# Sixteen routed experts: every token through every expert, or rows grouped by expert in tiles of 256

## The chip, the cores and the metric

The kernel runs on one core of one Trainium2 chip. A core has TensorE (matmuls, accumulating in the eight banks of PSUM), VectorE, ScalarE and Pool (GpSimd) beside it, and SyncE, which here only issues DMAs. The engines run their own instruction streams in order and meet at semaphores. The metric is the device time of one execution, in microseconds.

## The reference, cut to what matters

Two layers, each a cross-attention and a feed-forward part on x (4 x 256 tokens of 512). The change touches the last part only, a router with 16 experts, of which each token uses four, and one shared expert:

```python
# x: 1024 tokens x 512, already layer-normalised; H=512, I=256, E=16, TOPK=4
scores = sigmoid(x @ gate_w.T) + bias
topk_w, topk_idx = top_k(scores, TOPK)
topk_w = topk_w / (sum(topk_w) + 1e-20)
cw = sum(one_hot(topk_idx, E) * topk_w[..., None], axis=1)      # 1024 x 16, four non-zero in a row
g = einsum('th,eih->eti', x, Wg)
u = einsum('th,eih->eti', x, Wu)
z = silu(g) * u
zw = z * cw.T[:, :, None]
out = einsum('eti,ehi->th', zw, Wd)
out = out + silu(x @ Sg.T) * (x @ Su.T) @ Sd.T                  # the shared expert
```

The result is added to x. Which expert gets how many rows is known only at run time; 1024 x 4 = 4096 pairs of token and expert are there in all.

## The kernel before

Tokens stand in tiles of 128 rows: `TOK` = 8 tiles in all, `QT` = 2 in each of the `B` = 4 batches; `KT` = 4 pieces of 128 make up the 512 columns of a row. All matrix products go through `unit_mm` (L881, its matmul L884): each operand is split into a high part, rounded to fp32r, and a low part, the rest; a product is three matmuls (`THREE`: high by high, high by low, low by high). So every weight and every activation has to be split before TensorE takes it: a copy makes the high part, a subtraction the low one.

The kernel goes through the layers in sequence: attention of layer 0 and its feed-forward part, attention of layer 1 (by batch and by group of heads, in a loop on each engine), then the router and the experts. SyncE issues all loads in program order. At its start it loads constants, the first contexts (`load_ctx`, two slots), weights of layer 1's keys and values and of the first feed-forward part, and further contexts as their slots come free.

The last stage. `x_all` holds all tokens in SBUF. VectorE normalises token tiles into `xnat` (L2142), TensorE transposes them (`x_transposes`, L1391), ScalarE and VectorE make the high and low parts `xnT_all`, eight groups of matmuls give the logits, ScalarE's sigmoid (L1716) the scores, VectorE the ranks (`ranks`, `link` L2025; rank instructions at L2037) and from them `cw`, the weight of each expert for each token, with a 17th column of ones for the shared expert.

Then one loop runs on each engine over 17 experts, the shared one last. In an expert:
- SyncE: `load_expert` (L636) brings 128 x 3072 of weights (gate, up and down) into one of two slots `raw_e`, once the slot's last split is done.
- Pool: `split_expert` (L860) copies all 3072 columns for the high part (L864) and subtracts for the low part (L866), in `ew`.
- TensorE: `expert` (L1418): four times 24 matmuls of 512 columns (gate and up for half the tokens and half the inner columns), then eight times 6 for the down projection, one token tile each, into four PSUM banks in turn. That is 96 + 48 = 144 matmuls of 512 columns.
- ScalarE: the silu and the high part of z; VectorE: the product with the up half, the low part of z, and for each token tile `x_all += cw * result` from PSUM (L2186).

After the last expert SyncE writes `x_all` to the output in one DMA.

## Time and profile before

| what | value |
|---|---|
| median of three runs | 3970.92 us (3969.28 to 3971.53) |
| the profiled execution's own time | 3968.55 us |
| its span in the trace | 3966.8 us |
| TensorE busy | 3816.9 us, 96% |
| VectorE, ScalarE, Pool busy | 62%, 51%, 36% |
| DMA over the span | 160.06 MB, mean 40 GB/s |
| TensorE's share of the chain that ended last | 89% |

Times are of one execution, taken by the hardware profiler. A busy share is over the whole span. L with a number is a line of the kernel. In a group of instructions "out<-in" are the program's names, then partitions and elements; "idle before" is the time in which the engine stood idle just before instructions of the group, with the work whose end ended most of it. The chain of waits is followed back from the last instruction to whatever released each step. A window gives what each engine did in one stretch of time, and the TensorE clock that was granted in it, as a share of the full 2.4 GHz.

### The profile page before, as it was taken

Reading aid. Unit: us, or ns where it says so; the run is one execution under the profiler, and the core shown is the slowest. Engines: PE = TensorE matmul, PEld = TensorE weight load, DVE = VectorE, ACT = ScalarE, POOL = GpSimd, SP = SyncE. Lnnn points to the kernel's source line nnn. Section 1 sums busy time; section 2 is a strip of 40 time slices with the busy share of each in tenths; the row PEclk is TensorE's granted clock in tenths of the full one; section 3 lists DMA queues with packets and bytes.
Section 4 is the critical chain, followed back from the end, with each engine's and each line's share of the span. In section 5 each row is a group of like instructions: output and inputs, shape, how many; then the busy total and the mean of one; then the engine's idle time right before and its main releaser. Section 6 shows DMA issues by size and latency. Waiting matters only on the chain.

```text
span 3966.8 us, 76625 instructions
## 1 busy us (share of the span) xinstructions
PE 3816.9 (96%) x24636; PEld 3384.1 (85%) x24636; DVE 2451.3 (62%) x4927; ACT 2028.4 (51%) x4905; POOL 1410.2 (36%) x1766
## 2 busy tenths in 40 slices
PE   7999998999999999999999999999999997899999
PEld 5777775999999999999999999999999996788887
DVE  5666665666666666666666666666666666533333
ACT  4788893555555555555555555565555554111111
POOL 4778895222223422223232222242222222233331
PEclk9999999999999999999999999999999999899999
DMA  4000001110000200001110011011010002111110
GB/s 163 34 1 1 34 1 70 36 40 26 32 26 32 93 27 26 32 26 39 74 38 32 26 34 40 26 71 38 27 47 26 26 32 76 48 48 48 48 48 21
DMA packets 52284, 160.06 MB, mean 40 GB/s; under 512 B 8640, under 2 KB 8640, under 8 KB 52032
## 3 DMA queue, kind: packets, MB, share of 16 engines
q1 hardware_dynamic: 52160, 158.50, 11.2%
q8 instruction: 67, 1.10, 0.1%
q14 instruction: 57, 0.47, 0.0%
HBM read 151.14 MB, written 7.34 MB: 40 GB/s over the span
## 4 chain that ended last, share of the span: by engine, by line
PE 89%; DVE 4%; issue 4%; POOL 1%; ACT 1%; DMA 0%; DVEq 0%; SPq 0%; POOLq 0%; ACTq 0%
PE ps L884 64%; PE ps L1221 9%; PE ps L964 2%; PE ps L1004 2%; PE ps L985 2%; PE ps L1005 2%; PE ps L999 1%; PE ps L1028 1%; PE ps L1323 1%; DVE arena_r L1759 1%; PE ps L1338 1%; PE ps L1142 1%; DVE arena_f L1807 1%; ACT arena_r L1455 1%; PE ps L1018 1%
## 5 line engine op out<-in xcount | busy, mean ns | idle before, releaser
L884 PE MATMUL ps<-arena_r 128*128 128x256 f32 (+4 forms) x17808 | 2942.8, 318 | 27.8 <-DVE arena_r L1759 13.8
L884 PEld LDWEIGHTS ps<-arena_r 128*128 128x128 f32 (+1 forms) x17808 | 2538.7, 187 | 257.4 <-DVE arena_r L1759 23.2
L1455 ACT ACTIVATE arena_r<-ps 128x512 fp32r<-128x512 f32 (+6 forms) x1546 | 703.2, 470 | 701.5 <-PE ps L1221 377.6
L1759 DVE TENSOR_TENSOR arena_r<-ps,arena_r 128x512 fp32r<-128x512 f32 (+5 forms) x1470 | 751.8, 524 | 481.0 <-ACT arena_r L1455 472.9
L1807 DVE CUSTOM_DVE_ANT_0 arena_f<-ps,arena_f 128x801 f32<-128x801 f32 (+1 forms) x512 | 523.2, 1022 | 260.0 <-PE ps L884 237.6
L1221 PE MATMUL ps<-arena_f 128*128 128x128 f32 (+1 forms) x3328 | 505.5, 274 | 39.8 <-DVE arena_r L1759 21.2
L692 POOL CAST arena_r<-arena_f 128x512 fp32r<-128x512 f32 x196 | 120.9, 617 | 1124.5 <-PE ps L884 966.9
L1589 ACT ACTIVATE arena_f<-arena_f 128x1601 f32<-128x1601 f32 x256 | 418.0, 1633 | 129.5 <-DVE arena_f L1811 129.3
L1221 PEld LDWEIGHTS ps<-arena_f 128*128 128x128 f32 (+1 forms) x3328 | 378.9, 140 | 59.4 <-DVE arena_r L1759 30.8
L1833 DVE TENSOR_REDUCE arena_f<-ps 128x1 f32<-128x800 f32 (+1 forms) x256 | 252.2, 990 | 157.8 <-PE ps L964 154.7
L722 POOL TENSOR_TENSOR arena_r<-arena_f,arena_r 128x512 fp32r<-128x512 f32 x235 | 299.1, 1288 | 72.4 <-ACT arena_r L1455 71.9
L1455 ACT ACTIVATE arena_r<-arena_f 128x512 fp32r<-128x512 f32 (+1 forms) x559 | 297.6, 532 | 4.2 <-DVE arena_f L2170 4.2
L1642 ACT ACTIVATE arena_f<-ps 128x128 f32<-128x128 f32 (+1 forms) x416 | 115.5, 278 | 320.4 <-PE ps L884 309.6
L1730 ACT ACTIVATE arena_f<-ps 128x512 f32<-128x512 f32 x68 | 40.5, 597 | 466.9 <-PE ps L884 454.7
L1928 DVE SCALAR_TENSOR_TENSOR arena_f<-ps,arena_f 128x512 f32<-128x512 f32 x256 | 189.6, 748 | 85.4 <-PE ps L884 85.4
L802 POOL TENSOR_TENSOR arena_f<-arena_f 128x1 f32<-128x1 f32 (+1 forms) x416 | 224.9, 541 | 34.9 <-POOL arena_f L799 0.4
L2170 DVE TENSOR_TENSOR arena_f<-arena_f,ps 128x512 f32<-128x512 f32 x68 | 46.6, 687 | 302.3 <-ACT arena_f L1730 302.3
L695 POOL TENSOR_TENSOR arena_r<-arena_f,arena_r 128x512 fp32r<-128x512 f32 x196 | 216.1, 1102 | 15.7
L799 POOL TENSOR_SCALAR arena_f<-arena_f 128x1 f32<-128x1 f32 (+1 forms) x416 | 79.1, 190 | 372.8 <-ACT arena_f L1642 370.0
L985 PE MATMUL ps<-arena_r 128*128 128x512 f32 (+1 forms) x416 | 191.5, 461 | 1.4 <-ACT arena_r L1455 0.9
L1496 ACT ACTIVATE arena_f<-ps 128x512 f32<-128x512 f32 (+1 forms) x278 | 164.9, 596 | 43.9 <-PE ps L985 42.2
L864 POOL CAST arena_r<-arena_f 128x3072 fp32r<-128x3072 f32 x17 | 47.0, 2762 | 373.7 <-PE ps L884 373.7
(134 smaller groups left out, 3402.9 us busy)
## 6 DMA issues: line engine op xcount, KB each, us to landing
arena_f<-in_wq SPq DMA_DIRECT2D x66, 512.0 KB, 3.5
arena_f<-in_wo SPq DMA_DIRECT2D x64, 512.0 KB, 3.5
spare<-in_ctx_t SPq DMA_DIRECT2D x32, 800.5 KB, 8.6
arena_f<-in_wg SPq DMA_DIRECT2D x17, 512.0 KB, 3.5
arena_f<-in_wu SPq DMA_DIRECT2D x17, 512.0 KB, 4.4
arena_f<-in_wd SPq DMA_DIRECT2D x17, 512.0 KB, 5.6
arena_f<-in_wk SPq DMA_DIRECT2D x33, 256.0 KB, 3.6
arena_f<-in_wv SPq DMA_DIRECT2D x33, 256.0 KB, 2.6
```

Of the source, the lines that this page charges most:

```text
L695: return pool.tensor_tensor(dsts[1], src, raw(dsts[0]), ALU.subtract)
L722: pool.tensor_tensor(p_lo[i % 4], p_f[k % RING0], raw(p_hi[i % 4]), ALU.subtract).then_inc(pool_l0, 1)
L802: pool.tensor_tensor(rk[0:n, t:t + 1], mid[0:n, 0:1], half_exp[0:n, 0:1], ALU.pow).then_inc(pool_rk, 1)
L884: ins = pe.matmul(dst, left[a], right[c], start=start and n == 0, stop=stop and n == len(parts) - 1)
L985: pe.matmul(ps[0:n, T[k % 2], :], k0[p // PAIRS % 2][:, t * P:t * P + n], q0[p % 4], start=True, stop=True).then_inc(pe_st, 1)
L1221: ins = pe.transpose(ps[0:n, plan.bank(("T", s)), c:c + P], probs[:, j % 2, q, t * P:t * P + n], ident)
L1455: return act.activation(dst, src, ACT.Copy, **kw)
L1589: act.activation(probs[:, j % 2, q, 0:NK], probs[:, j % 2, q, 0:NK], ACT.Exp, bias=negmax[:, j % 2, q:q + 1], accum_out=rowsum[:, j % GRP, ...
L1759: return dve.tensor_tensor(dst, src, raw(hi), ALU.subtract)
L1807: dve.tensor_tensor_reduce(dst, s_half(h, w), mask_sb[:, q, k0_:k0_ + w], 1.0, first, ALU.add, ALU.max, acc).then_inc(dve_s, 1)
L1833: dve.tensor_reduce(mneg[:, p % 2, n % 8:n % 8 + 1], s_half(h, HALVES[h][1]), AX_X, ALU.max, negate=True).then_inc(dve_mq, 1)
L1928: dve.scalar_tensor_tensor(out=cols, in0=ps[:, bank, :], scalar=rinv[:, j % 2, q:q + 1], in1=cols, op0=ALU.mult, op1=ALU.add).then_inc(dve ...
```

## The change

Only the last stage's arithmetic is arranged anew, with what it needs at the start of the program.

Each (token, expert) pair gets a place: expert e owns 1024 consecutive rows of a DRAM array `xs_d`, and the pairs of an expert stand there from its first row on, in the order of the tokens. A row is 529 numbers (`ROW`): the 512 of the normalised token, the token's number, the 16 weights. A tile is 256 such rows of one expert (`S` = 256 columns of its transposed form). However the pairs fall, 31 tiles (`TILES`) hold them all; tiles that are not needed point to a spare tile.

- At the start of the program Pool makes one row of zeros with a token number beyond 1024, and SyncE writes it to all 66 x 256 rows of `xs_d` (33 DMAs, 35.8 MB), so that places no pair takes are harmless. SyncE waits for these writes before the loads behind them in its program.
- VectorE normalises straight into `xrow`, ranks as before, and TensorE turns the chosen pairs (`sel`) into counts by two matmuls (`positions`: a triangle of ones and all ones). VectorE makes from these the place of each pair (`slot_i`) and a table of expert and place for each of the 31 tiles.
- Pool issues 32 indirect DMAs, one for each token tile and choice, that scatter 128 rows each into `xs_d`.
- The shared expert runs first, densely, as in the kernel before (96 + 48 matmuls of 512 columns), and is added to `x_all`; SyncE copies `x_all` to a DRAM array `acc_d`.
- For each tile SyncE reads the expert and the place from the table into registers and loads that expert's weights and the tile's rows. TensorE (a tile): `up` 24 matmuls of 256 columns, eight transposes of the next tile's rows, `up` 24 more, `down` of the tile before, 12 matmuls of 512 columns. The copies for the high parts of the weights go to ScalarE, in pieces of 512 columns; the low parts of gate and up are Pool's, those of down VectorE's.
- ScalarE multiplies each result row by its weight (`weighted_rows`), and Pool adds 128 rows at a time to `acc_d` by an indirect accumulating DMA (`accumulate`), two for each tile. Each waits until the one before has landed, since a token may stand in both.
- At the end SyncE copies `acc_d` to the output, DRAM to DRAM.

The loops over experts are gone: the tiles are written out one after the other on every engine. The semaphores `dma_ctx1` and `dma_xall` are merged into `dma_ctx` and `dma_x`, with counts moved to fit.

```diff
+CAP = TOK // QT
+TILES = (TOK * P * TOPK + E1 * (QT * P - 1)) // (QT * P)
+SPARE_TILE = E1 * CAP
+ROW = D + 1 + E1
+SHARED = 4
...
+        xs_d = nc.dram_tensor("xs_d", (SPARE_TILE + 2, QT, P, ROW), F32, kind="Internal").ap()
+        acc_d = nc.dram_tensor("acc_d", (TOK * P + P, D), F32, kind="Internal").ap()
...
             load_ctx(1)
+            sp.wait_ge(pool_fill, 2)
+            rows_all = xs_d.rearrange("r q p c -> p (r q) c")
+            fills = (SPARE_TILE + 2) * QT // 4
+            for i in range(fills):
+                sp.dma_start(rows_all[:, 4 * i:4 * i + 4, :], strided(fill, 0, (0, 4), (1, ROW))).then_inc(dma_fill, 16)
+            sp.dma_start(acc_d[TOK * P:], x[0, 0]).then_inc(dma_fill, 16)
+            sp.wait_ge(dma_fill, 16 * (fills + 1))
             sp.dma_start(kv_part(1), wk[0]).then_inc(dma_raw[1], 16)
...
+            def load_gu(e, s):
                 n = KT * INNER
+                sp.dma_start(raw_e[s % 2][:, 0:n], wg[e]).then_inc(dma_wgu[s % 2], 16)
+                sp.dma_start(raw_e[s % 2][:, n:2 * n], wu[e]).then_inc(dma_wgu[s % 2], 16)
...
+            def load_rows(j):
+                r = sp.value_load(table[0:1, 1, j:j + 1].bitcast(I32), min_val=0, max_val=SPARE_TILE)
+                sp.dma_start(xg[j % 2], xs_d.rearrange("r q p c -> r p q c")[r]).then_inc(dma_xg[j % 2], 16)
...
+            load_gu(E1, 0)
+            load_d(E1, 0)
+            sp.wait_ge(dve_tab, 2)
+            e = expert_of(0)
+            load_gu(e, 1)
+            load_d(e, 1)
+            sp.wait_ge(dma_sc, 16 * TOK * TOPK)
+            load_rows(0)
+            load_rows(1)
+            e = expert_of(1)
+            sp.wait_ge(pool_wl, 4)
+            load_gu(e, 2)
+            sp.wait_ge(dve_wl, 2)
+            load_d(e, 2)
+            sp.wait_ge(dve_dn, TOK + DN0)
+            sp.dma_start(acc_d[0:TOK * P].rearrange("(t p) d -> p t d", p=P), x_all).then_inc(dma_init, 16)
+            for j in range(2, TILES):
+                s = j + 1
+                e = expert_of(j)
+                sp.wait_ge(pe_mx, TOK + 2 * (j - 1))
+                sp.wait_ge(dve_wt, j - 1)
+                load_rows(j)
+                sp.wait_ge(pool_wl, 4 * (s - 1))
+                load_gu(e, s)
+                sp.wait_ge(dve_wl, 2 * (s - 1))
+                load_d(e, s)
+            sp.wait_ge(dma_acc, 16 * QT * TILES)
+            sp.dma_start(out.rearrange("b t p d -> (b t p) d"), acc_d[0:TOK * P]).then_inc(dma_out, 16)
             sp.wait_ge(dma_out, 16)
...
+            pool.memset(fill, 0.0).then_inc(pool_fill, 1)
+            pool.wait_ge(pool_fill, 1)
+            pool.iota(fill[:, D:D + 1], pattern=[[0, 1]], base=TOK * P, channel_multiplier=1,
...
-            def split_expert(e, slot, loads, tmp_n):
-
...
-                pool.tensor_copy(ew[slot][0], raw_e[slot]).then_inc(pool_tmp, 1)
-                pool.wait_ge(pool_tmp, tmp_n)
-                pool.tensor_tensor(ew[slot][1], raw_e[slot], raw(ew[slot][0]),
-                                   ALU.subtract).then_inc(pool_split, 1)
...
+            def gu_lows(s, pieces):
+
+                for i in pieces:
+                    cols = slice(512 * i, 512 * i + 512)
+                    pool.wait_ge(act_whg, 4 * s + i + 1)
+                    pool.tensor_tensor(ew[s % 2][1][:, cols], raw_e[s % 2][:, cols], raw(ew[s % 2][0][:, cols]),
+                                       ALU.subtract).then_inc(pool_wl, 1)
...
+            def accumulate(j, q):
+
+                n = QT * j + q
+                pool.wait_ge(act_ev, n + 1)
+                if n:
+                    pool.wait_ge(dma_acc, 16 * n)
+                else:
+                    pool.wait_ge(dma_init, 16)
+                pool.indirect_dma_start(
+                    out=acc_d, out_offset=bass.IndirectOffsetOnAxis(ap=id_tile[:, j % 4, q:q + 1].bitcast(U32), axis=0),
+                    in_=y_sb[j % 2][:, q, :], in_offset=None, compute_op=ALU.add).then_inc(dma_acc, 16)
+
+            gu_lows(0, range(4))
+            pool.wait_ge(dve_cw, 1)
+            pool.wait_ge(dve_slot, 1)
+            xs_rows = xs_d.rearrange("r q p c -> (r q p) c")
+            for t in range(TOK):
+                for k in range(TOPK):
+                    pool.indirect_dma_start(
+                        out=xs_rows, out_offset=bass.IndirectOffsetOnAxis(ap=slot_i[:, t, k:k + 1].bitcast(U32), axis=0),
+                        in_=xrow[:, t, :], in_offset=None).then_inc(dma_sc, 16)
+            gu_lows(1, range(4))
+            for j in range(TILES):
+                for q in range(QT):
+                    if j >= 2:
+                        accumulate(j - 2, q)
+                    if j + 1 < TILES:
+                        gu_lows(j + 2, range(2 * q, 2 * q + 2))
+            for j in range(TILES - 2, TILES):
+                for q in range(QT):
+                    accumulate(j, q)
...
-            def expert(e, buf):
-
-                pe.wait_ge(pool_split, base + 1 + e)
-                for c in range(2):
...
+            def positions():
+
...
+                for i, left in enumerate((tri128, ones)):
+                    ins = pe.matmul(ps[:, U, i * P:(i + 1) * P], left, sel.rearrange("p t e -> p (t e)"), start=True,
...
+            def rows_transposed(j):
+
+                pe.wait_ge(dma_xg[j % 2], 16 * (j // 2 + 1))
...
+            def up(j, it):
+
+                pe.wait_ge(pool_wl, 4 * (j + 2))
+                pe.wait_ge(dve_xlo, TOK + 2 * (j + 1))
+                if j >= 2:
+                    pe.wait_ge(dve_z, SHARED + Z0 + 2 * (j - 2) + it + 1)
+                for which in range(2):
+                    w = [gu_w((j + 1) % 2, part, which) for part in range(2)]
...
+            def down(j):
+
+                pe.wait_ge(dve_zl, SHARED + Z0 + 2 * (j + 1))
...
+                    if j:
+                        pe.wait_ge(act_ev, QT * (j - 1) + q + 1)
...
+            pe.wait_ge(act_lg, 1)
+            pe.wait_ge(pool_wl, 4)
+            shared_up(0)
+            shared_up(1)
+            positions()
+            shared_up(2)
+            shared_up(3)
+            pe.wait_ge(dve_wl, 2)
+            for t in range(TOK):
+                shared_down(t)
+            pe.wait_ge(dve_z, 4 + Z0)
+            rows_transposed(0)
+            for j in range(TILES):
+                up(j, 0)
+                if j + 1 < TILES:
+                    rows_transposed(j + 1)
+                up(j, 1)
+                if j:
+                    down(j - 1)
+            down(TILES - 1)
...
+            def gu_highs(s):
+
+                for i in range(4):
+                    cols = slice(512 * i, 512 * i + 512)
...
+                    copy(ew[s % 2][0][:, cols], raw_e[s % 2][:, cols]).then_inc(act_whg, 1)
...
+            def weighted_rows(j):
+
+                act.wait_ge(dve_wt, j + 1)
+                if j == 0:
+                    act.wait_ge(dma_init, 16)
+                if j >= 2:
+                    act.wait_ge(dma_acc, 16 * QT * (j - 1))
+                for q in range(QT):
+                    act.wait_ge(pe_dn, TOK + QT * j + q + 1)
+                    copy(y_sb[j % 2][:, q, :], ps[:, 6 + q, :], scale=w_tile[:, j % 4, q:q + 1]).then_inc(act_ev, 1)
+
+            rows_high(0)
+            for j in range(TILES):
+                if j + 1 < TILES:
+                    if j:
+                        act.wait_ge(pe_gu, SHARED + 2 * j)
+                    else:
+                        act.wait_ge(pe_gu, 4)
+                    gu_highs(j + 2)
+                silu_tile(j, 0)
+                if j + 1 < TILES:
+                    rows_high(j + 1)
+                z_high(j, 0)
+                if j:
+                    act.wait_ge(pe_dn, TOK + QT * (j - 1))
+                if j == 1:
+                    act.wait_ge(pe_dn, TOK)
+                d_highs(j + 1)
+                silu_tile(j, 1)
+                z_high(j, 1)
+                if j:
+                    weighted_rows(j - 1)
+            weighted_rows(TILES - 1)
...
-                dve.tensor_scalar(xnat[t % 2], x_all[:, t, :], mv[:, t, 0:1], rstd[:, t:t + 1],
+                dve.tensor_scalar(xrow[:, t, 0:D], x_all[:, t, :], mv[:, t, 0:1], rstd[:, t:t + 1],
...
+            dve.tensor_scalar(sel, rank, float(TOPK), None, ALU.is_lt).then_inc(dve_sel, 1)
+            link(b, dve.scalar_tensor_tensor(out=wraw, in0=rank, scalar=float(TOPK), in1=sc, op0=ALU.is_lt,
...
-            dve.tensor_tensor(cw[:, :, 0:E1], rank, strided(wsum, 0, (1, TOK), (0, E1)),
+            dve.tensor_tensor(xrow[:, :, D + 1:], wraw, strided(wsum, 0, (1, TOK), (0, E1)),
                               ALU.mult).then_inc(dve_cw, 1)
-            dve.wait_ge(dve_cw, 1)
...
+            dve.wait_ge(pe_lg, TOK + 1)
...
+                link(b, dve.tensor_tensor(run[:, t, :], run[:, t - 1, :], totals[:, t - 1, :], ALU.add))
+            link(b, dve.tensor_tensor(slots, run, ps[:, U, 0:P].rearrange("p (t e) -> p t e", e=E1), ALU.add))
...
+                link(b, dve.scalar_tensor_tensor(out=pick_k, in0=rank, scalar=float(k), in1=slots, op0=ALU.is_equal,
+                                                 op1=ALU.mult))
+                link(b, dve.tensor_reduce(strided(slot_k[:, 0, :], k, (TOPK, TOK)), pick_k, AX_X, ALU.add))
+            dve.tensor_copy(slot_i.bitcast(U32), slot_k).then_inc(dve_slot, 1)
...
+            dve.tensor_copy(table[:, 0, :].bitcast(I32), e_of).then_inc(dve_tab, 1)
+            dve.tensor_copy(table[:, 1, :].bitcast(I32), row_of).then_inc(dve_tab, 1)
...
+            for t in range(TOK):
+                dve.wait_ge(pe_dn, t + 1)
+                dve.tensor_tensor(x_all[:, t, :], x_all[:, t, :], ps[:, 4 + t % 4, :], ALU.add).then_inc(dve_dn, 1)
...
+            def rows_weights(j):
+
+                dve.wait_ge(dma_xg[j % 2], 16 * (j // 2 + 1))
...
+                dve.tensor_copy(id_tile[:, j % 4, :].bitcast(U32),
+                                xg[j % 2][:, :, D:D + 1].rearrange("p q c -> p (q c)"))
+                dve.tensor_reduce(w_tile[:, j % 4, :], w_pick, AX_X, ALU.add).then_inc(dve_wt, 1)
...
+            for j in range(TILES):
+                product_tile(j, 0)
+                if j + 1 < TILES:
+                    rows_weights(j + 1)
+                    rows_low(j + 1)
+                z_low_tile(j, 0)
+                d_lows(j + 1)
+                product_tile(j, 1)
+                z_low_tile(j, 1)
```

Pool in an expert pass of the loop before (`arena_f` and `arena_r` are the fp32 and the fp32r half of SBUF, here the raw and the split weights):

```order
L862 ISA [waits pe_dn]
L864 CAST arena_r<-arena_f 128x3072 [waits dma_raw0]
L865 ISA
L866 TENSOR_TENSOR arena_r<-arena_f,arena_r 128x3072 [waits pool_tmp]
L876 REGISTER_ALU
L864 CAST arena_r<-arena_f 128x3072 [waits pe_dn,dma_raw1]
L865 REGISTER_ALU
L866 TENSOR_TENSOR arena_r<-arena_f,arena_r 128x3072 [waits pool_tmp]
L873 REGISTER_ALU
```

Pool now, from the shared expert's low parts into the first tiles (`xs_d` and `acc_d` are the two DRAM arrays, `spare_4232_64` is `xrow`, `spare_32_91` the places, `spare_8_94` the token numbers of a tile):

```order
L972 TENSOR_TENSOR arena_r<-arena_f,arena_r 128x512 [waits act_whg] x4
L993 DMA xs_d<-spare_4232_64,spare_32_91 16896x529 [waits dve_slot,dve_cw]
L993 DMA xs_d<-spare_4232_64,spare_32_91 16896x529 x31
L972 TENSOR_TENSOR arena_r<-arena_f,arena_r 128x512 [waits act_whg] x12
L983 DMA acc_d<-arena_f,spare_8_94 1152x512 [waits dma_init,act_ev]
L972 TENSOR_TENSOR arena_r<-arena_f,arena_r 128x512 [waits act_whg] x2
L983 DMA acc_d<-arena_f,spare_8_94 1152x512 [waits dma_acc,act_ev]
L972 TENSOR_TENSOR arena_r<-arena_f,arena_r 128x512 [waits act_whg] x2
```

Two passes of 3072 columns for each expert are gone; 32 scatters stand behind the shared expert's low parts, and from the third tile on an accumulating DMA stands ahead of each pair of low parts, waiting for ScalarE's rows and for the landing of the one before.

TensorE at the head of an expert before (one wait for Pool's split of the whole expert):

```order
L1425 ISA [waits pool_split]
L884 MATMUL ps<-arena_r 128x512 [waits dve_z]
L884 MATMUL ps<-arena_r 128x512 x23
L1425 REGISTER_ALU
L884 MATMUL ps<-arena_r 128x512 [waits dve_z]
L884 MATMUL ps<-arena_r 128x512 x23
```

TensorE now, one tile and the head of the next (L1010 is the matmul of `unit_mm`, L1582 the transposes):

```order
L1010 MATMUL ps<-arena_r 128x256 [waits dve_z,dve_xlo,pool_wl]
L1010 MATMUL ps<-arena_r 128x256 x23
L1582 MATMUL ps<-arena_f 128x128 [waits dve_xlo,dma_xg1]
L1582 MATMUL ps<-arena_f 128x128 x7
L1010 MATMUL ps<-arena_r 128x256 [waits dve_z,dve_xlo,pool_wl]
L1010 MATMUL ps<-arena_r 128x256 x23
L1010 MATMUL ps<-arena_r 128x512 [waits act_ev,dve_wl,dve_zl]
L1010 MATMUL ps<-arena_r 128x512 x5
L1010 MATMUL ps<-arena_r 128x512 [waits act_ev]
L1010 MATMUL ps<-arena_r 128x512 x5
```

A group of 24 matmuls is half as wide, each tile asks for Pool's low parts and for VectorE's low rows, eight transposes stand between the two groups, and the down projection of the tile before waits for ScalarE's eviction.

## Rows read from the trace of the kernel before

**Rows 1.** The page: busy time, share of the span and instructions of each engine.
```profile
PE 3816.9 (96%) x24636; PEld 3384.1 (85%) x24636; DVE 2451.3 (62%) x4927; ACT 2028.4 (51%) x4905; POOL 1410.2 (36%) x1766
```

**Rows 2.** Chain of waits from 3380 us on: start us, us, what.
```profile
3398.82 0.29 ACT arena_f L1716
...
3399.55 2.29 DVE arena_f L2037
...
3411.38 0.30 DVE arena_f L2157
...
3411.69 0.18 DVE arena_f L2158
...
3414.05 544.30 PE ps L884 x2400
...
3958.49 0.75 DVE arena_f L2186
```

**Rows 3.** Windows: us; busy PE, PEld, DVE, ACT, POOL; granted clock, DMA share, GB/s.
```profile
800.00:900.00 100.00, 98.13 (x730) 92.32 (x729) 68.82 (x152) 55.05 (x136) 22.62 (x41) 1.00 0.10 36
...
3360.00:3366.00 6.00, 0.00 (x0) 0.00 (x0) 3.31 (x13) 0.00 (x0) 2.73 (x3) 0.50 1.02 404
3390.00:3399.00 9.00, 8.79 (x44) 8.68 (x42) 3.02 (x6) 4.71 (x8) 0.00 (x0) 0.50 0.02 5
...
3403.00:3407.00 4.00, 4.00 (x18) 3.22 (x18) 3.93 (x3) 0.00 (x0) 0.00 (x0) 0.98 0.00 0
...
3482.00:3515.00 33.00, 33.00 (x147) 27.36 (x146) 11.07 (x16) 4.58 (x8) 9.57 (x2) 1.00 0.14 51
```

**Rows 4.** Groups by shape from 3380 us: count | busy us, mean ns.
```profile
L884 PE MATMUL ps<-arena_r 128*128 128x512 f32 x2448 | 557.2, 390 | 2.4 <-DVE arena_f L2170 1.6 <-ACT arena_f L1716 0.8
...
L864 POOL CAST arena_r<-arena_f 128x3072 fp32r<-128x3072 f32 x15 | 41.3, 2752 | 373.7 <-PE ps L884 373.7
```

**Rows 5.** TensorE in time order, attention: start us, us, engine line operation, count.
```profile
1522.10 1.03 PE L1338 MATMUL ps<-arena_f 128*128 128x128 f32 x8
...
1522.89 3.09 PE L884 MATMUL ps<-arena_r 128*128 128x256 f32 x24
...
1527.49 1.67 PE L884 MATMUL ps<-arena_r 128*128 128x256 f32 x12
...
1529.02 1.66 PE L884 MATMUL ps<-arena_r 128*128 128x256 f32 x12
```

**Rows 6.** Groups by shape, whole span: count | busy us, mean ns.
```profile
L722 POOL TENSOR_TENSOR arena_r<-arena_f,arena_r 128x512 fp32r<-128x512 f32 x235 | 299.1, 1288 | 72.4 <-ACT arena_r L1455 71.9
...
L1455 ACT ACTIVATE arena_r<-arena_f 128x512 fp32r<-128x512 f32 x303 | 190.5, 629 | 4.2 <-DVE arena_f L2170 4.2
```

**Rows 7.** All engines in time order, router's stretch: start us, us, engine line operation.
```profile
3365.16 9.74 DVE L2142 TENSOR_SCALAR arena_f<-arena_f 128x512 f32<-128x512 f32 x2 [2.46 <-POOL arena_f L717]
3367.90 6.71 POOL L866 TENSOR_TENSOR arena_r<-arena_f,arena_r 128x3072 fp32r<-128x3072 f32 x1
...
3374.79 0.34 SPq L638 DMA_DIRECT2D arena_f<-in_wg  x1
...
3378.30 6.28 DVE L2142 TENSOR_SCALAR arena_f<-arena_f 128x512 f32<-128x512 f32 x1
...
3389.96 0.54 DVE L2142 TENSOR_SCALAR arena_f<-arena_f 128x512 f32<-128x512 f32 x1
```

**Rows 8.** DMA issues: tensors, queue, count, KB each, median us from issue to landing.
```profile
x_mid<-arena_f SPq DMA_DIRECT2D x7, 512.0 KB, 2.8
arena_f<-x_mid SPq DMA_DIRECT2D x7, 512.0 KB, 4.8
...
out_x<-arena_f SPq DMA_DIRECT2D x1, 2048.0 KB, 7.2
```

**Rows 9.** In time order, SyncE's third context load and TensorE's first use of it.
```profile
33.90 1.84 SPq L537 DMA_DIRECT2D spare<-in_ctx_t  x4
...
249.94 1.02 PE L1028 MATMUL ps<-spare,spare 128*128 128x512 f32 x2
```

352 lines of the change are left out of this document (238 added, 114 removed).

## The prediction

> **What bounds the kernel now.** I read the page first, then the chain of waits of the last stage, then its groups by shape, its windows and the order of its instructions. The page gives TensorE 96% of the span, VectorE 62%, the others less [rows 1]; the reader is to see that no other engine is near it. The change touches the last stage, so that stage alone is priced. Its chain [rows 2] starts with the sigmoid of the router (3398.82, 0.29 us), runs through the ranks on VectorE, and from 3414.05 is one piece: 544.30 us of 2400 matmuls of 512 columns, 0.2268 us each, at the full 2.4 GHz (granted clock 1.00 in the expert windows [rows 3]). All the stage's 2448 matmuls stand in one group that waited 2.4 us in all [rows 4]. An expert is 144 matmuls, so 144 x 0.2268 = 32.7 us; 17 of them run, 16 routed and one shared. So TensorE's work is the price of the stage, and everything else hides: Pool's idle time there ends on TensorE, and the loads move 51 GB/s in an expert's window where 404 GB/s were moved at the stage's start [rows 3]. From the end of the sigmoid (3399.1) to the span's end (3966.8) are 567.7 us. The span is 1.75 us short of the profiled execution's 3968.55 us, which is 2.4 us below the median of 3970.92.
>
> **The change part by part.** I count again from the sigmoid.
>
> *Matmuls removed.* 16 x 32.7 = 523 us go. What comes is 31 tiles of 48 matmuls of 256 columns, 12 of 512 and 8 transposes. In the attention a group of 12 such matmuls and a transpose comes every 1.53 us, and 8 transposes take 0.79 us [rows 5], so 256 columns cost (1.53 - 0.10)/12 = 0.119 us. A tile is 48 x 0.119 + 12 x 0.2268 + 0.8 = 9.2 us on TensorE, 31 of them 286 us. If TensorE went on setting the pace, the stage would lose 237 us before its new start and end are paid.
>
> *Other engines in a tile.* ScalarE: six 512-wide weight copies at 0.629, and two copies of rows, two silus, two z copies and two weighted evictions that I estimate at 0.5 each from that row: 7.8 us. VectorE has fewer passes of such widths, about 5 us. Pool: four low parts at 1.288 = 5.2 us [rows 6] and two accumulating scatters. Loads: 1.5 MiB of weights and 0.54 MB of rows, 2.1 MB at 404 GB/s = 5.2 us. Each is under 9.2 us alone; the loads are asked for a tile ahead and have that tile as cover.
>
> *The accumulating scatters.* Here is the new wait. Each scatter waits until the one before has landed, and Pool runs in order: queued behind the waiting scatter are two low parts of the gate and up weights, and behind those the next tile's first matmul, which waits for all four. So Pool's time for a tile is 2 x max(Λ, X + 2.6), Λ being issue to landing of one accumulate and X Pool's time to issue it. ScalarE closes a second loop: it evicts a tile's down projection last and only then copies the next gate and up highs, so from the end of one TensorE tile to the last low part that the next but one waits for are 0.5 + Λ + X + 2.6 us; that is longer than 2Λ only where X is over Λ - 3.1, and over 9.2 where Λ + X is over 6.1. Neither Λ nor X is in the trace: there is no DMA from Pool in it. X: SyncE issues a DMA in 0.34 us [rows 7]; a Pool instruction over 3072 columns takes 2.75 us [rows 4]; I take 1.5, near Pool's own 1.29 us for one 512-wide pass. Λ: from below the 2.8 us of a 512 KB write to DRAM; from above a read and a write one after the other, 4.8 + 2.8 = 7.6 us, since an accumulate reads its destination [rows 8]. I take 5.5: a little above the middle of 5.2, because half of each tile's time the rings also carry loads. That makes a tile 11.0 us (the second loop 10.1) and Pool's chain of 62 scatters 341 us; TensorE then waits 1.8 us a tile.
>
> The Trainium skill, DMA: Bandwidth & Descriptors, section Anatomy of one DMA — SWDGE (gpsimd) path, gives a DMA from this engine about 2.0 us and bytes/436e3; as an estimate that is 2.6 us for 256 KB, and the tile would be TensorE's again, as in the first rival. No run here shows it, and it is not stated for a DMA that adds.
>
> *The new start.* VectorE's ranks take the same five 2.3 us instructions; then come about 25 small ones of 0.18 to 0.30 us [rows 2] up to the list of places: 17.4 us after the sigmoid. Pool then issues 32 scatters, 32X = 48 us. Their last landing (about 3), the register load, the load of the rows (0.5 + 4.8 [rows 7, 8]), transposes, the high and the low copy make 11.5 us to the first tile. The shared expert (32.7 us, which waits for VectorE until about 24 us) ends near 51 us and hides under the scatters' 17.4 + 48 + 11.5 = 77 us; if the scatters were free it would be the bound, so that is what lies underneath. In the wait the clock falls to 1.2 GHz, as it stood in the router's stretch (granted 0.50), and was back 4 us after dense work began [rows 3]: 2 us.
>
> *The router.* VectorE's normalising passes took 9.74 us for two and 6.28 us for one while Pool's 6.71 us pass ran, and 0.54 us without it [rows 7]. Pool's long passes are gone, its short ones (5.2 us and a few number rows) remain: between 0 and 11.5 us gained, I take 8.
>
> *The end.* The output went out in 7.2 us of a 7.5 us tail [rows 2, 8]; now two accumulates and a DRAM to DRAM copy, which I put at 9, follow the last tile.
>
> *The start of the program.* SyncE now writes 35.8 MB of filler and waits for it before its later loads. At 404 GB/s that is 89 us, at the rate of the output (2048 KB in 7.2 us [rows 8], 291 GB/s) 123 us, from about 30 us on. Queued behind it are the weights of a much later stage and the third context load, issued at 33.90 before and first used at 249.94 [rows 9]: 216 us of cover, so nothing. Were that cover gone, each further us of filler would be one of TensorE. Pool's two filler instructions stand ahead of the first variance, on the way to TensorE's first work: about 1 us. The merged semaphores cost nothing: same producers, same counts.
>
> *Sum.* Sigmoid's end 3399.1 - 8 + 1 = 3392. Places 3409.5. Scatters 3457.5. First tile about 3469. First accumulate two ups, half a down and an eviction later, 15 us: 3484. 62 x 5.5 = 341: 3825. Copy out: 3834. Outside the span 1.75: 3836; to the median 2.4: **3838 us**. With both unknowns left open this is 3449 + 32X + 62Λ.
>
> **The rivals.**
> (a) TensorE keeps the pace: Λ under 4.6. For it: a plain 512 KB write lands in 2.8 us. Against it: an accumulate moves more than a write. 3409.5 + 32 (X = 1) + 11.5 + 286 + 8 (the last tile's z parts and eviction) + 7 (two accumulates) + 9 + 4 (outside the span, and to the median) = 3767 us.
> (b) Slower than before: Pool's chain is longer than the dense stage. It decides from 32X + 62Λ = 522, that is Λ = 7.6 at X = 1.5 or 7.1 at X = 2.5. For it: the sum of a read and a write is 7.6, and loads share the rings. Λ = 8 and X = 2.5 give 3449 + 80 + 496 = 4025 us.
> (c) The clock: if TensorE's short work between waits were granted 1.2 GHz throughout, a tile would be 2 x 9.2 = 18.4 us and the time 3409.5 + 48 + 11.5 + 570 + 24 + 4 = 4067 us. Against it: in the attention, with waits every few us, the windows hold 1.00; for it: the router's stretch stayed at 0.50 with TensorE busy 8.79 of 9 us [rows 3]. The Trainium skill, TensorE: Matmul & The Clock Gate, section HAM oscillation — how this bites in real kernels, describes a loop of short work and DMA waits that starts each round at the low clock; that is this rival, and the attention's rows speak against it here.
> (d) The change does not do what it says: if the tiles ran for used experts only, fewer than 31 would run. The loop is written out for all 31, so no chance of its own.
>
> **How the numbers follow.** Forecast (Λ between 4.6 and 7.2): 0.52. (a) 0.24. (b) 0.18. (c) 0.04, and 0.02 for a filler or a stall that I don't see. This kernel's measurements tell 0.2%, 8 us, from no change. Faster: 0.52 + 0.24 less the edge of the forecast, 0.75; within 0.2%: 0.04; slower: 0.21. The range runs from X = 1 and TensorE's pace, 3765, to Λ = 7.7 and X = 2: 3449 + 64 + 477 = 3990.
>
> **What would show it.** Right: in the tiles TensorE is idle 1 to 2 us each, its wait ends on Pool's low part, and Pool's own wait ends on an accumulate's landing; the spacing of accumulates is about 5.5 us; 32 scatters take about 48 us with TensorE idle for some 25 us of them. (a) would show accumulates waiting for ScalarE's eviction. (b) would show 7 us or more between accumulates. (c) would show 0.50 in the tile windows. Wrong altogether would be a TensorE that waits for rows, weights or registers from SyncE, or a third batch that starts late in the first 250 us.

## The result and the profile after

The changed kernel takes 3922.76 us (median; 3921.3 to 3923.82) against 3971.23 us for the kernel before in the same comparison: a ratio of 0.9878, with an interval of 0.9861 to 0.9895. The forecast was 3838 us in a range of 3765 to 3990. The sign was right and the time lay in the range, but the gain is 48 us where 133 were forecast. So the question is where 85 us went.

The page of the kernel after, to be read against [rows 1]:

```profile
PE 3631.3 (93%) x24444; PEld 3261.3 (83%) x24444; DVE 2481.0 (63%) x5052; ACT 2171.3 (55%) x5217; POOL 1542.8 (39%) x1962
...
xs_d<-arena_f SPq DMA_DIRECT2D x33, 1058.0 KB, 16.1
```

TensorE is 186 us less busy than before, and the span is only 46 us shorter (3920.5 against 3966.8). The rest is new idle time. The chain of waits in the last stage, from 3388 us on, with the columns of [rows 2]:

```profile
3391.54 12.95 PE ps L1010 x48
...
3409.53 0.19 DVE spare L2426
...
3450.66 2.89 DMA xs_d<-spare,spare
...
3454.30 3.92 DMA arena_f<-xs_d
...
3462.29 12.62 DMA arena_f<-in_wu
...
3484.00 10.34 DMA acc_d<-arena_f,spare
```

Up to here the forecast holds to the microsecond, partly by luck: places at 3409.7 (forecast 3409.5), the first accumulate at 3484.0 (forecast 3484). From there 62 accumulates were to take 5.5 us each, 341 us. They took 427.8 us: the first starts at 3484.00 and the copy to the output at 3911.84, 6.90 us each. The copy then ends at 3920.5, 8.7 us where 9 were put. So 87 us too many lie between the first accumulate and the copy, and that is the whole miss.

The loop of two tiles, as the chain tells it (short pieces left out):

```profile
3542.04 9.47 DMA acc_d<-arena_f,spare
...
3551.55 0.69 issue
3552.24 1.55 POOL acc_d L983
3553.79 2.53 POOL arena_r L972 x2
...
3556.37 5.49 PE ps L1010 x24
...
3563.43 1.89 DVE arena_r L2014 x3
3565.32 2.51 issue
3567.84 1.28 DVE arena_r L2014 x2
...
3569.82 0.67 ACT arena_f L1639
...
3570.75 9.47 DMA acc_d<-arena_f,spare
```

28.7 us for two tiles, 14.4 each (where the loop runs otherwise, 3694 to 3774, some 13). Of the four landings in two tiles only the long one lies on this chain; from it the chain goes through Pool's low parts, TensorE's matmuls, VectorE's passes and ScalarE's eviction to the next long one. The same stretch in order of time, Pool first, then SyncE, VectorE and TensorE (start, us, engine, line, operation; in brackets the idle time ahead of it and what ended it):

```profile
3542.04 1.55 POOL L983 DMA_INDIRECT acc_d<-arena_f,spare  x1 [2.80 <-ACT arena_f L1639]
...
3552.24 1.55 POOL L983 DMA_INDIRECT acc_d<-arena_f,spare  x1 [6.08 <-DMA acc_d<-arena_f,spare]
...
3558.03 1.55 POOL L983 DMA_INDIRECT acc_d<-arena_f,spare  x1 [1.72 <-DMA acc_d<-arena_f,spare]
...
3563.50 1.55 POOL L983 DMA_INDIRECT acc_d<-arena_f,spare  x1 [1.37 <-DMA acc_d<-arena_f,spare]
3564.53 3.09 POOL L972 TENSOR_TENSOR arena_r<-arena_f,arena_r 128x512 fp32r<-128x512 f32 x2
3570.75 1.55 POOL L983 DMA_INDIRECT acc_d<-arena_f,spare  x1 [3.13 <-ACT arena_f L1639]
...
3542.14 0.38 SPq L711 DMA_DIRECT2D arena_f<-xs_d  x1
3542.72 0.33 SPq L700 DMA_DIRECT2D arena_f<-in_wg  x1
3543.15 0.38 SPq L701 DMA_DIRECT2D arena_f<-in_wu  x1
...
3556.48 0.33 SPq L700 DMA_DIRECT2D arena_f<-in_wg  x1
3556.91 0.38 SPq L701 DMA_DIRECT2D arena_f<-in_wu  x1
...
3547.63 1.62 DVE L2014 TENSOR_TENSOR arena_r<-arena_f,arena_r 128x256 fp32r<-128x256 f32 x3
...
3564.64 4.48 DVE L2014 TENSOR_TENSOR arena_r<-arena_f,arena_r 128x256 fp32r<-128x256 f32 x3
...
3556.37 5.49 PE L1010 MATMUL ps<-arena_r 128*128 128x256 f32 x24 [7.45 <-POOL arena_r L972]
```

And the window of these last 24 matmuls (columns as in [rows 3]):

```profile
3556.37:3561.86 5.49, 5.49 (x25) 5.49 (x26) 0.00 (x0) 0.00 (x0) 3.83 (x3) 0.50 0.87 233
```

Three things stand in these rows. First, the spacings of the accumulates are 10.2, 5.8, 5.5 and 7.2 us: the one at 3542.04 goes out together with the rows and the gate and up weights (1.5 MB issued within 1.1 us of it), and its landing takes 9.5 us where the three after it take 5.1, 4.7 and 4.4. From a landing to Pool's next issue go 0.7 us more. Second, the last spacing ends on ScalarE, not on a landing: ScalarE's eviction stands behind the high part of z, that behind VectorE's product, and that behind three VectorE passes of 4.48 us in all. The same three took 1.62 us at 3547.63, where Pool stood idle; these began while Pool made its two low parts (3564.53 to 3567.6) and went on when these were done. Third, after 7.45 us of waiting TensorE's 24 matmuls took 5.49 us at a granted clock of 0.50, that is 1.2 GHz, where 24 x 0.119 = 2.9 were counted at the full clock.

### The profile page after: what moved, and what is told of

Read it like the earlier page. It is cut to its first block, busy times and chain, and to the rows that moved or that the text cites. A ratio compares the mean times of both kernels' runs of the same rounds, so it can differ in the third digit from the quotient of the medians.

```text
span 3920.5 us, 76837 instructions
## 1 busy us (share of the span) xinstructions
PE 3631.3 (93%) x24444; PEld 3261.3 (83%) x24444; DVE 2481.0 (63%) x5052; ACT 2171.3 (55%) x5217; POOL 1542.8 (39%) x1962
## 4 chain that ended last, share of the span: by engine, by line
PE 78%; DMA 6%; DVE 5%; issue 5%; POOL 3%; ACT 2%; DVEq 0%; POOLq 0%; SPq 0%; ACTq 0%
PE ps L1010 52%; PE ps L1347 9%; DMA acc_d<-arena_f,spare 5%; DVE arena_r L2014 2%; PE ps L1090 2%; PE ps L1130 2%; PE ps L1111 2%; PE ps L1131 2%; PE ps L1125 1%; PE ps L1154 1%; PE ps L1449 1%; POOL xs_d L993 1%; ACT arena_r L1639 1%; PE ps L1268 1%; PE ps L1464 1%
## 5 line engine op out<-in xcount | busy, mean ns | idle before, releaser
L1010 PE MATMUL ps<-arena_r 128*128 128x256 f32 (+3 forms) x17364 | 2732.0, 310 | 139.3 <-POOL arena_r L972 99.4
L1010 PEld LDWEIGHTS ps<-arena_r 128*128 128x128 f32 (+1 forms) x17364 | 2386.4, 190 | 303.6 <-POOL arena_r L972 110.3
L1639 ACT ACTIVATE arena_r<-ps 128x512 fp32r<-128x512 f32 (+6 forms) x1608 | 738.2, 476 | 701.5 <-PE ps L1347 377.0
L2014 DVE TENSOR_TENSOR arena_r<-ps,arena_r 128x512 fp32r<-128x512 f32 (+4 forms) x1532 | 792.3, 530 | 485.7 <-ACT arena_r L1639 474.7
L1639 ACT ACTIVATE arena_r<-arena_f 128x512 fp32r<-128x512 f32 (+1 forms) x749 | 386.8, 539 | 124.7 <-DVE arena_f L2506 84.3
L810 POOL TENSOR_TENSOR arena_r<-arena_f,arena_r 128x512 fp32r<-128x512 f32 x235 | 298.9, 1288 | 72.4 <-ACT arena_r L1639 71.9
L2014 DVE TENSOR_TENSOR arena_r<-arena_f,arena_r 128x256 fp32r<-128x256 f32 (+1 forms) x386 | 226.9, 601 | 15.7 <-ACT arena_r L1639 15.5
L783 POOL TENSOR_TENSOR arena_r<-arena_f,arena_r 128x512 fp32r<-128x512 f32 x196 | 216.1, 1103 | 15.7
L972 POOL TENSOR_TENSOR arena_r<-arena_f,arena_r 128x512 fp32r<-128x512 f32 x128 | 192.1, 1768 | 14.2 <-ACT arena_r L1639 14.2
L1130 PE MATMUL ps<-arena_r 128*128 128x512 f32 x352 | 168.4, 478 | 4.1 <-POOL arena_r L810 3.0
```

Source lines behind the costliest of these rows:

```text
L783: return pool.tensor_tensor(dsts[1], src, raw(dsts[0]), ALU.subtract)
L810: pool.tensor_tensor(p_lo[i % 4], p_f[k % RING0], raw(p_hi[i % 4]), ALU.subtract).then_inc(pool_l0, 1)
L1010: ins = pe.matmul(dst, left[a], right[c], start=start and n == 0, stop=stop and n == len(parts) - 1)
L1130: pe.matmul(ps[:, Y, :], keys, p_hi[i % 4][0:n], start=t == 0, stop=False)
L1639: return act.activation(dst, src, ACT.Copy, **kw)
L2014: return dve.tensor_tensor(dst, src, raw(hi), ALU.subtract)
```

## The experiments

Theory 1 was made of the three. Its rival was that a landing takes as long as it does for a reason of its own, so that nothing else counts. The times without the accumulates, without the weights (alone and with the earlier eviction), with thin low parts and with SyncE's other order are of one run each; the others are medians of four.

**The pace without accumulates.** Pool's scatter replaced by the signal that it would give:

```diff
-                pool.indirect_dma_start(
...
-                    in_=y_sb[j % 2][:, q, :], in_offset=None, compute_op=ALU.add).then_inc(dma_acc, 16)
+                pool.sem_inc(dma_acc, 16)
```

> The accumulating scatters are left out (the output is the shared expert's part and x alone); Pool still waits for ScalarE's rows at the same places. This gives the pace without any landing. Theory 1: 9.2 to 10.5 us a tile, and the last accumulate's wait of 4 us gone: 3484 + 31 x 9.9 + 9 = about 3800 us, TensorE's clock back at 1.00. Rival 2: VectorE held by Pool and the clock keep a tile over 12 us, 3865 us or more.

3763.7 us. The window of this kernel (columns as in [rows 3]):

```profile
3500.00:3740.00 240.00, 240.00 (x1746) 227.47 (x1746) 141.07 (x286) 176.05 (x363) 131.45 (x104) 1.00 0.67 224
```

TensorE is never idle in these 240 us, at the full clock. The chain of this kernel gives a tile 0.88 + 8.50 = 9.4 us, where 9.2 were worked out in the forecast:

```profile
3716.19 0.88 PE ps L1580 x8
3717.06 8.50 PE ps L1008 x60
```

The first rival of the prediction, 3767 us, is this kernel but for the two accumulates in its sum. So the accumulates cost 159 us in all, and without them the loads, VectorE and ScalarE cost nothing in these tiles.

**Loads out of the way.**

```diff
-                sp.dma_start(raw_e[s % 2][:, 0:n], wg[e]).then_inc(dma_wgu[s % 2], 16)
...
+                np_ = P if s < 3 else 1
+                sp.dma_start(raw_e[s % 2][0:np_, 0:n], wg[e][0:np_]).then_inc(dma_wgu[s % 2], 16)
```

(and the same for `wu` and `wd`: from the fourth set on one partition of 128 is loaded)

> From the fourth set of weights on, only one of 128 partitions of the gate, up and down weights is loaded (three packets of 4 KB for each tile in place of 1.5 MB); row loads, accumulates and all waits stay, and the tiles compute with stale weights. Theory 1: the first accumulate of each pair of tiles takes 10.2 us in place of 5.5 because it enters the rings together with 1.5 MB of loads. Then every spacing of accumulates falls to 5.3 to 6 us, two tiles take about 24 us in place of 28.6 or less, and the time falls to 3835 to 3855 us. Rival 2: the landing is long for another reason (its own adding, order on Pool and ScalarE); then the 10 us spacings stay and the time stays above 3905 us.

3871.4 us: 51 us of the 85, less than expected. One loop of two tiles:

```profile
3557.48 1.55 POOL L985 DMA_INDIRECT acc_d<-arena_f,spare  x1 [3.13 <-ACT arena_f L1641]
...
3564.09 2.02 POOL L985 DMA_INDIRECT acc_d<-arena_f,spare  x1 [2.48 <-DMA acc_d<-arena_f,spare]
...
3570.06 1.56 POOL L985 DMA_INDIRECT acc_d<-arena_f,spare  x1 [1.43 <-DMA acc_d<-arena_f,spare]
...
3575.41 1.55 POOL L985 DMA_INDIRECT acc_d<-arena_f,spare  x1 [1.24 <-DMA acc_d<-arena_f,spare]
```

The spacing of 10.2 has become 6.6 (the 0.5 MB of rows still goes out beside it), 6.0 and 5.4 follow, and the wait for ScalarE, 3.13 us here, stays as it was. So the landing is lengthened by the loads, and something else is left.

**The eviction earlier.** ScalarE evicts the down projection ahead of the high part of z:

```diff
+                if j:
+                    weighted_rows(j - 1)
                 z_high(j, 1)
-                if j:
-                    weighted_rows(j - 1)
```

> The changed kernel with one change of order on ScalarE: the two weighted evictions of a tile's down projection stand ahead of the second high part of z in place of behind it. That high part waits for VectorE's product, which waits behind VectorE's low parts, and those stand still while Pool's low passes run: in the trace a VectorE pass of 256 columns that takes 0.42 us took up to 2.9 us. Theory 1 (three costs add up in the loop of two tiles: the landing beside the loads 4.7 us, VectorE held by Pool 2.4 us, the slow clock 2.5 us): the accumulates start 2 to 3 us earlier once in two tiles, 31/2 x 2.4 = 37 us: about 3885 us. Rival 2 (only the landings count, they are a chain without slack): within 8 us of 3923, since the landings would wait for each other instead.

3892.9 us, ratio to before 0.9804 (0.9788 to 0.982): 30 us. Pool's waits for ScalarE over the whole stage fall from 49.8 us to 13.1. The stretch from the first accumulate to the copy is 23 us shorter (404.8 us), and the first accumulate itself starts 5.5 us earlier, at 3478.5.

**Both.**

> Two causes taken away at once: the earlier eviction on ScalarE, and from the fourth set on only one partition of the weights loaded (stale weights compute). Alone they gave 3893 and 3871 us against 3923. Theory 1 (the landing beside the loads and VectorE held by Pool are separate costs of the same loop, and what is left under them is a landing of 5.3 to 5.5 us, 62 times): 3923 - 30 - 51 = 3842 us, spacings between 5.2 and 6.5. Rival 2 (both stand for one cost, a late first accumulate, and only one of them counts): 3865 us or more.

3838.1 us: 51 + 30 = 81 was to be expected from the two, and it is 85. One stretch of its accumulates:

```profile
3554.80 1.55 POOL L985 DMA_INDIRECT acc_d<-arena_f,spare  x1 [3.10 <-DMA acc_d<-arena_f,spare]
...
3560.20 1.56 POOL L985 DMA_INDIRECT acc_d<-arena_f,spare  x1 [1.34 <-DMA acc_d<-arena_f,spare]
...
3565.70 1.55 POOL L985 DMA_INDIRECT acc_d<-arena_f,spare  x1 [1.40 <-DMA acc_d<-arena_f,spare]
```

5.4 and 5.5 us, 5.62 on average over all 62. This is close to the kernel that the prediction described, at the time that it gave, and the time is in part luck: the landings here are 4.87 us on average, not 5.5, and each is followed by 0.7 us until Pool's next issue, which the prediction put at nothing.

**Two accumulators.** One for each half of a tile, so that an accumulate waits for the one two places back, in its own DRAM array (`acc0` is zero for both); the second array starts as zeros and is added to the output at the end:

```diff
-                if n:
-                    pool.wait_ge(dma_acc, 16 * n)
+                if j:
+                    pool.wait_ge(dma_acc[q], acc0[q] + 16 * j)
...
-                    in_=y_sb[j % 2][:, q, :], in_offset=None, compute_op=ALU.add).then_inc(dma_acc, 16)
+                    in_=y_sb[j % 2][:, q, :], in_offset=None, compute_op=ALU.add).then_inc(dma_acc[q], 16)
```

> Two DRAM accumulators in place of one, one for the first and one for the second 128 rows of a tile; an accumulate waits only for the one two places before it, in its own accumulator; the second is added to the output at the end by one more accumulating copy, some 10 us. Theory 1 (the landing of an accumulate, 5.5 alone and 10 beside the loads, stands ahead of the next tile's low parts): Pool's waits for landings nearly vanish, a tile takes 10 to 11 us (9.2 of TensorE's work, some of it at 1.2 GHz), and the time is 3484 + 31 x 10.5 + 10 + 8 + 10, about 3840 us. Rival 2 (TensorE's clock and VectorE held by Pool set the tile, the landing only fills the gap): a tile stays over 12.5 us and the time over 3890 us.

3851.4 us, ratio 0.9701 (0.9685 to 0.9718). No accumulate waits for a landing any more, and still a tile takes 11.5 us and not 9.4. The groups by shape from 3500 to 3740 us (columns as in [rows 4]) of this kernel, and then of the same kernel with Pool's low parts cut to 32 columns:

```profile
L975 POOL TENSOR_TENSOR arena_r<-arena_f,arena_r 128x512 fp32r<-128x512 f32 x84 | 129.7, 1845 | 0.0
...
L2022 DVE TENSOR_TENSOR arena_r<-arena_f,arena_r 128x256 fp32r<-128x256 f32 x42 | 73.8, 1757 | 10.2 <-ACT arena_r L1646 10.2
```

```profile
L977 POOL TENSOR_TENSOR arena_r<-arena_f,arena_r 128x32 fp32r<-128x32 f32 x104 | 56.3, 823 | 0.6 <-ACT arena_r L1648 0.5
...
L2024 DVE TENSOR_TENSOR arena_r<-arena_f,arena_r 128x256 fp32r<-128x256 f32 x52 | 21.9, 421 | 12.6 <-ACT arena_r L1648 12.6
```

> Two accumulators, the eviction where it was, and Pool's low parts from the fourth set on over 32 columns in place of 512 (the rest of them stays stale). Theory 1 (in the kernel with two accumulators a tile takes 11.5 us because VectorE's low parts stand still during Pool's passes, which makes ScalarE's eviction late): VectorE's pass of 256 columns falls from a mean of 1.76 us to 0.42 to 0.5, a tile takes 9.2 to 9.6 us, TensorE waits for next to nothing, and the time is 3851 - 31 x 2.1 = 3787 us. Rival 2 (the two scatters' own 1.55 us of Pool, or memory that the scatters share, hold VectorE): the passes stay over 1.2 us and the time over 3825 us.

3792.0 us, and VectorE's pass of 256 columns goes from 1757 to 421 ns though nothing of it was changed; TensorE is busy 239.84 of 240 us. It is Pool's passes that hold VectorE, not the scatters, which are the same in both. The passes that read PSUM (the rows' low parts) were not held: 0.68 us on average in both. The Trainium skill, SBUF — State Buffer, section Who interferes with whom, states that a VectorE instruction with two SBUF inputs contends with a GpSimd instruction that reads SBUF, and that one with at most one SBUF input does not, outside the modes in which VectorE uses both of its ports. For these two kinds of pass the traces agree (1757 against 421 ns, and 0.68 us). But the normalising passes of [rows 7], one SBUF input and SBUF as target, were held too, so one input alone is not safe; in which mode they ran no row shows.

**Two accumulators and the earlier eviction.**

> Two accumulators and the earlier eviction together. With two accumulators a tile took 11.5 us (spacings of 4.3 and 7.2), and Pool waited for ScalarE's eviction, not for a landing: the eviction started 4 to 5 us after TensorE's last matmul of that tile, behind VectorE's held passes. Theory 1: with the eviction ahead the tile comes down to 9.3 to 10 us, TensorE's clock stays at 1.00: 3851 - 31 x 1.8 = about 3795 us. Rival 2 (Pool's own work of 2 x (1.55 + 3.1) us and the held VectorE set 11 us): stays over 3835 us.

3807.0 us, ratio 0.9588 (0.9572 to 0.9604): faster than both kernels, 163 us under the one before. Most tiles take 9.7 us, 10.0 on average. VectorE is held as much as ever (its pass is at 1796 ns), but TensorE's waits for the low parts over the stage come to 9 us, where they were 38 with two accumulators alone.

**Pool's order.** All four low parts ahead of the tile's two accumulates:

```diff
-                for q in range(QT):
-                    if j >= 2:
-                        accumulate(j - 2, q)
-                    if j + 1 < TILES:
-                        gu_lows(j + 2, range(2 * q, 2 * q + 2))
+                if j + 1 < TILES:
+                    gu_lows(j + 2, range(4))
+                for q in range(QT):
+                    if j >= 2:
+                        accumulate(j - 2, q)
```

> On Pool all four low parts of a tile stand ahead of its two accumulates in place of two behind each. Theory 1: TensorE's wait for the low parts goes; what is left is the chain of 62 landings, three of four at 5.5 and one at 9.7 us, 6.5 on average, 403 us in place of 427: about 3898 us, or less if the loads come to lie elsewhere. Rival 2 (the landings alone already set the pace): within 5 us of 3923.

3951.6 us, 29 us slower than the changed kernel: both theories were wrong. The token numbers and weights of a tile have four buffers, and VectorE, which writes them just ahead of the rows' low parts, now waits for an accumulate four tiles back (VectorE's waits from 3500 to 3740 us, 16 tiles: total, times, longest):

```profile
DVE spare L2487 <- DMA acc_d<-arena_f,spare: 116.7, 16, 8.0
```

With eight buffers (`id_tile` and `w_tile`):

> The low parts ahead of the accumulates once more, now with eight buffers of token numbers and weights in place of four. With four VectorE waited 7 us in each tile for an accumulate four tiles back, and with it the next tile's rows. Theory 1: that wait goes, and what was forecast for the order comes: landings back to back, 6.5 us on average, 3880 to 3900 us. Rival 2 (the landings beside the loads set 10 and 5.4 us in each tile whatever else waits): 15.3 us a tile as measured with four, within 8 us of 3951.

3922.5 us, ratio 0.9872 (0.9847 to 0.9897). The wait is gone, and the gain isn't the expected one. The chain now runs through Pool alone:

```profile
3602.55 6.46 DMA acc_d<-arena_f,spare
...
3609.74 1.55 POOL acc_d L983
3611.29 3.85 POOL arena_r L972 x4
...
3616.47 5.78 DMA acc_d<-arena_f,spare
```

The accumulate at 3609.74 has landed before the four low parts behind it are done, so one spacing in two is Pool's own work, 6.7 us, and the other is a landing beside loads: 6.8 on average, no better than the 6.9 of the changed kernel. Four low parts in a row also hold VectorE through all of them, but that is not on the chain. VectorE and Pool in order of time:

```profile
3610.23 7.57 DVE L2014 TENSOR_TENSOR arena_r<-arena_f,arena_r 128x256 fp32r<-128x256 f32 x3
...
3610.75 5.55 POOL L972 TENSOR_TENSOR arena_r<-arena_f,arena_r 128x512 fp32r<-128x512 f32 x4
```

Three passes that take 1.62 us with Pool idle take 7.57.

**SyncE's order.** Gate and up weights asked for ahead of the rows:

```diff
+                sp.wait_ge(pool_wl, 4 * (s - 1))
+                load_gu(e, s)
                 sp.wait_ge(pe_mx, TOK + 2 * (j - 1))
                 sp.wait_ge(dve_wt, j - 1)
                 load_rows(j)
-                sp.wait_ge(pool_wl, 4 * (s - 1))
-                load_gu(e, s)
```

> The changed kernel with one change of order on SyncE: a tile's gate and up weights are asked for ahead of its rows, as soon as their slot is free, and so not together with the rows. Theory 1 (the first accumulate of a pair lands late because 1.5 MB enter the rings within a microsecond of it): the 1 MB of weights goes out about 3 us earlier, the spacing of 10.2 us shrinks to 7 to 8, and the time to 3875 to 3900 us. Rival 2 (any load in flight delays it the same): within 10 us of 3923.

3916.4 us, 6 less, in a single run. The long spacing shrinks to between 7.8 and 9.1, and now every tile has one (8.1, 5.4, 8.6, 5.4 and so on). Spreading the loads moved the cost. It isn't simply a matter of what is in flight: in the changed kernel the gate and up weights issued at 3556.48 and 3556.91 are under way when the accumulate at 3558.03 goes out, and its spacing is 5.5 us. Which order of rows, weights and accumulate costs what was not separated.

**The clock.** 30 matmuls on data at hand ahead of each tile's wait:

```diff
-                pe.wait_ge(pool_wl, 4 * (j + 2))
...
+                if it == 0 and j >= 1:
+                    for i in range(30):
+                        pe.matmul(ps[:, 2 * (j % 2) + it, 0:S], xt_hl[j % 2][0][:, i % KT, 0:P],
+                                  xt_hl[j % 2][0][:, i % KT, :], start=True, stop=True)
+                pe.wait_ge(pool_wl, 4 * (j + 2))
```

> The changed kernel with 30 more matmuls of 256 columns ahead of each tile's wait for the low parts, on data that is there, into a bank that is written anew behind them: TensorE works 3.6 us of the 7.5 us that it waits once in two tiles. Theory 1 (the slow clock after the wait costs 2.5 us in the loop of two tiles): the clock of the tiles goes from 0.87 to 0.95 or more, and the time falls by up to 31/2 x 2.5 = 39 us, less where the added matmuls stand in the way of a tile that would not wait: 3885 to 3915 us. Rival 2 (the clock costs nothing that the landings don't hide): 3923 us or more, up to 3960 where the added matmuls stand in the way.

3924.6 us, ratio 0.9883 (0.9866 to 0.9899). The windows of the changed kernel and of this one:

```profile
3500.00:3740.00 240.00, 181.34 (x1164) 168.36 (x1163) 115.47 (x187) 115.23 (x238) 140.54 (x102) 0.86 0.72 186
```

```profile
3500.00:3740.00 240.00, 224.72 (x1661) 214.71 (x1660) 128.65 (x187) 116.36 (x238) 141.08 (x102) 0.99 0.72 188
```

The granted clock went from 0.86 to 0.99, and the time did not move. Two things take up what the clock gives back. The 24 matmuls behind the wait at 3610.32 take 3.15 us and not 5.49, and so VectorE's passes for them come to lie beside Pool's:

```profile
3614.24 3.76 DVE L2491 TENSOR_TENSOR spare<-arena_f,spare 128x32 f32<-128x32 f32 x1
...
3619.41 5.28 DVE L2018 TENSOR_TENSOR arena_r<-arena_f,arena_r 128x256 fp32r<-128x256 f32 x3
```

The first takes 0.18 us where Pool is idle, the second 1.62. And the added matmuls themselves come to stand on the chain in tiles that would not have waited:

```profile
3649.74 3.59 PE ps L1593 x30
```

From 3484 to 3907 us they make up 6.5% of the chain, 27 us. So this run does not show whether the slow clock has a cost of its own; that part of theory 1 stays open. What the other runs show is that it comes with the waits: 1.00 without accumulates, 0.99 with both causes taken away.

## Why the prediction missed

*Right.* Where the bound goes: Pool's wait for a landing, and TensorE's wait for the low parts queued behind it (99.4 of TensorE's idle microseconds in the stage end there). X was put at 1.5 and is 1.55. TensorE's tile was put at 9.2 and is 9.4. The 5.5 us for each accumulate were right for one without a burst, by luck: Λ is there about 4.7 us from issue to landing, and the 0.7 us from a landing to Pool's next issue, which the sum put at nothing, fill it up to 5.4.

*Wrong: the term 62Λ.* The step that failed is "I take 5.5: a little above the middle of 5.2, because half of each tile's time the rings also carry loads". That spreads the loads evenly. They come as a burst, rows, gate and up within a microsecond, and in the loop of two tiles that burst starts with an accumulate, so one landing in four meets all of it: 9.5 us where it is about 4.7 alone; 11 of the 62 took 8.8 us or more. A bound was at hand: [rows 3] has 404 GB/s for the rings, at which the 1.59 MB of three loads are 3.9 us more, where 4.8 were measured. All 62 landings together take 366 us, 5.9 each; with 45 us from landings to the next issue and 17 us beyond that, nearly all of them waits for ScalarE, they are the 428. Worth 51 us by the run without the loads. That the prediction's second loop, 0.5 + Λ + X + 2.6, comes to 14.2 with Λ = 9.5, near the measured 14.4 a tile, is chance: only one landing in four takes 9.5, and the loop that was measured takes two tiles and runs through VectorE, which that formula leaves out.

*Wrong: "VectorE has fewer passes of such widths, about 5 us. Each is under 9.2 us alone".* They are not alone. [rows 7] had the price: two normalising passes at 9.74 us beside Pool's pass, one at 0.54 without. The prediction used this row to credit the router with 8 us, and didn't apply it to the tiles, where Pool makes four low parts beside VectorE's own. It moved the eviction, and with it the accumulates: 30 us by the run with the earlier eviction.

*Errors that cancelled, ahead of the first accumulate.* The router gained 12.5 us, not 8 (from the last write of x, at 3351.05 before and 3355.90 after, to the sigmoid's end, 3399.1 and 3391.4). The program up to that write lost 4.85 us, not 1: 2.3 by the first use of a context (23.3 against 21.0 us), the rest later, and not traced further. A scatter takes Pool 1.26 us, not 1.5, 40 us for 32; the first tile's matmuls start at 3461.8, not 3469. Against that, 22 us and not 15 go from there to the first accumulate: the gate and up weights for the next tile landed 12.62 us after their issue, beside the rows, the copy of `x_all` and more weights; that burst was not in the sum. As forecast, the filler (issued from 26.3 us on, waited for until 136 us) cost nothing where the third context load stood: the first use at 249.94 is now at 252.26, the same 2.3 us later.

*The rivals.* The first met the time without accumulates (3767 against 3763.7), in part by chance: its sum has 7 us of accumulates that this kernel hasn't, 32 us of scatters for 40, and tiles of 9.2 for 9.4. Its condition was wrong, though its sign came in part: 15 accumulates waited for ScalarE's eviction. The second needed Λ = 7.6; the mean landing was 5.9, the mean spacing 6.9. The third, the clock, did come (0.86 over the tiles, 0.50 behind a long wait), as a consequence of the waits; what it costs of its own stays open. TensorE's waits were not the 1 to 2 us in each tile that were to show the forecast right: there were 23, of up to 8.7 us.

The prediction's own sentence on the Trainium skill (DMA: Bandwidth & Descriptors, Anatomy of one DMA — SWDGE (gpsimd) path) gave 2.6 us for 256 KB from Pool. The last plain scatter, 264 KB, landed in 2.89 us; the adding one never under 4.3 in any run.

## What to carry to other kernels

Where a transfer is waited for, look at what else is issued at that moment: price the landing beside that burst, not beside the mean traffic. Where work moves between Pool and VectorE, count for each VectorE pass that works on SBUF alone whether Pool runs at that moment, and keep such a pass off the way to whatever is waited for; here one such order, the eviction first, was worth 30 us. A chain of read-and-add transfers is best cut in two independent ones: with that and the earlier eviction the tile fell to 10.0 us on average, 0.6 above the 9.4 of TensorE's own work.

## What the runs showed of the hardware that was not expected

VectorE is held not for one Pool instruction but for as many as stand in a row: passes of 1.62 us took 4.48 us beside two Pool passes and 7.57 us beside four. An accumulating scatter of 256 KB into DRAM landed in 4.3 us at best, and in 4.7 in the median where the weights' loads were left out, a plain one of 264 KB in 2.9. An accumulate with 1.5 MB of loads issued just behind it landed in 9.5 us; one with 1 MB of loads issued 1.6 and 1.1 us ahead of it in 4.7. And a mean in a group of Pool's rows can mislead: its low part reads 1.85 us where a scatter stands ahead and 1.30 where none does, but the rows overlap there, and two low parts are done 2.53 us after the scatter's own row ends (3553.79).
